# Attention output products of two steps issued together, on odd steps, with the probabilities of four steps kept

### What is the reference?

```python
def heads(W):                                  # 16 heads of 8 elements
    return (x @ W.T).reshape(B, S, 16, 8).transpose(0, 2, 1, 3)
q, k, v = (heads(Wq), heads(Wk), heads(Wv))
attn = jnp.einsum('bhqd,bhkd->bhqk', q, k) * 8 ** -0.5
band = jnp.abs(idx[:, None] - idx[None, :]) <= 128
attn = jax.nn.softmax(jnp.where(band, attn, -jnp.inf), axis=-1)
out = jnp.einsum('bhqk,bhkd->bhqd', attn, v)
return out.transpose(0, 2, 1, 3).reshape(B, S, 128) @ Wo.T
```

### What does the change do?

`weighted` is called on odd steps only, for two steps in order: the step three before and the one two before. The call at the first step after the feed-forward is left out as before, and the two steps whose products run inside the feed-forward stay there. The buffer for the probabilities has four places instead of three, one for each tile of a unit, packed to the true widths.

```diff
-    RING = 3
+    RING = QT
...
-        probs = sb("probs", [P, RING, 4, 3 * P])
+        probs = sb("probs", [P, 4 * sum(P * (q_tiles(kt)[1] - q_tiles(kt)[0]) for kt in range(QT))])
...
+        def probs_of(t):
+            width = [P * (hi - lo) for lo, hi in map(q_tiles, range(QT))]
+            kt = t % QT
+            o = 4 * sum(width[:kt])
+            return probs[:, o:o + 4 * width[kt]].rearrange("p (j q) -> p j q", j=4)
+
...
-                                          lhs_v(b, kt, g, j), probs[:, t % RING, j, 0:P * (hi - lo)],
+                                          lhs_v(b, kt, g, j), probs_of(t)[:, j, :],
...
-                if LAG <= t < STEPS + LAG and not FFN_AT <= t < FFN_AT + LAG:
+                if t % 2 and t > LAG and t != FFN_AT + 1:
+                    weighted(t - LAG - 1)
                     weighted(t - LAG)
...
-                nc.scalar.activation(probs[:, t % RING, j, 0:P * (hi - lo)], ps[:, st_bank(n), 0:P * (hi - lo)],
+                nc.scalar.activation(probs_of(t)[:, j, :], ps[:, st_bank(n), 0:P * (hi - lo)],
```

More of the change, by code:

```diff
@@ L1341, in mask @@
                 if kt > 0:
-                    v = probs[:, t % RING, :, 0:P]
+                    v = probs_of(t)[:, :, 0:P]
                     last = nc.gpsimd.affine_select(out=v, in_=v, compare_op=ALU.is_ge, fill=0.0, base=0,
@@ L1347, in mask @@
                 if kt < QT - 1:
-                    v = probs[:, t % RING, :, w - P:w]
+                    v = probs_of(t)[:, :, w - P:w]
                     nc.gpsimd.affine_select(out=v, in_=v, compare_op=ALU.is_ge, fill=0.0, base=0,
```

### What does the profiler show before the change?

One profiled execution on the slowest core, in us unless ns is written; L12 is line 12 of the kernel. 1 busy time (PEld: TensorE's weight loads), 2 busy tenths in 40 slices (PEclk: granted clock), 3 DMA queues, 4 the chain that ended last, 5 costly groups with the idle time before them and its releaser, 6 DMA issues.

```text
span 236.3 us, 5380 instructions
## 1 busy us (share of the span) xinstructions
PE 218.7 (93%) x1743; PEld 156.9 (66%) x1743; DVE 166.4 (70%) x424; ACT 172.2 (73%) x438; POOL 139.0 (59%) x186
## 2 busy tenths in 40 slices
PE   7689998898999799999999999998999999999973
PEld 7335774565666466776899999985677666675522
DVE  7887876798868987476777766765865776763403
ACT  8656477698777558777877877777787787788851
POOL 6699059543498889345055545565545957884550
PEclk9999999999999999999999999999999999999998
DMA  6999500861323936670011100106932110104101
GB/s 199 309 210 222 144 19 3 124 69 45 98 65 76 131 91 224 181 144 16 0 36 36 36 33 33 44 33 188 165 76 56 28 46 4 44 6 134 46 0 47
DMA packets 31513, 20.44 MB, mean 86 GB/s; under 512 B 13072, under 2 KB 28560, under 8 KB 31488
## 3 DMA queue, kind: packets, MB, share of 16 engines
q1 hardware_dynamic: 29728, 17.43, 32.5%
q0 software_dynamic: 1248, 2.57, 3.6%
q10 hardware_dynamic: 512, 0.13, 0.3%
HBM read 9.74 MB, written 5.13 MB: 63 GB/s over the span
## 4 chain that ended last, share of the span: by engine, by line
PE 69%; DVE 8%; ACT 6%; POOL 4%; DMA 4%; issue 4%; SPq 3%; ACTq 0%; DVEq 0%; POOLq 0%
PE ps L564 15%; PE ps L580 14%; PE ps L541 11%; PE ps L650 9%; PE ps L638 9%; SPq L417 3%; ACT probs L1145 3%; DMA qst<-mT 3%; PE ps L499 2%; PE ps L716 1%; PE ps L503 1%; POOL rstd L1376 1%; PE ps L617 1%; PE ps L656 1%; PE ps L515 1%
## 5 line engine op out<-in xcount | busy, mean ns | idle before, releaser
L1145 ACT ACTIVATE probs<-ps 128x256 f32<-128x256 f32 (+1 forms) x256 | 98.4, 445 | 36.0 <-PE ps L564 33.9
L814 DVE TENSOR_REDUCE mneg<-ps 128x1 f32<-128x320 f32 (+1 forms) x192 | 91.3, 528 | 29.3 <-PE ps L541 28.4
L564 PE MATMUL ps<-qst,kst 97*128 97x256 f32 (+1 forms) x256 | 87.7, 361 | 1.5 <-DMA qst<-mT 0.7
L564 PEld LDWEIGHTS ps<-qst,kst 97*128 97x128 f32 x256 | 47.2, 189 | 36.6 <-ACT probs L1145 20.6
L541 PE MATMUL ps<-kst,qst 96*128 96x320 f32 (+2 forms) x256 | 63.5, 299 | 1.8 <-DVE qst L996 0.8
L1343 POOL TENSOR_SCALAR_AFFINE_SELECT probs<-probs 128x512 f32<-128x512 f32 x48 | 31.3, 652 | 37.0 <-ACT probs L1145 36.4
L541 PEld LDWEIGHTS ps<-kst,qst 96*128 96x128 f32 x256 | 44.7, 190 | 6.7 <-DVE mneg L814 2.3
L580 PE MATMUL ps<-probs,vp 128*32 128x256 f32 (+1 forms) x512 | 47.3, 444 | 0.7 <-POOL probs L1349 0.5
L1349 POOL TENSOR_SCALAR_AFFINE_SELECT probs<-probs 128x512 f32<-128x512 f32 x48 | 31.2, 650 | 18.1 <-ACT probs L1145 18.1
L1354 POOL DMA_INDIRECT f_dram<-ysb,dest x23 | 22.5, 977 | 25.4 <-DVE ysb L925 25.4
L638 PE MATMUL ps<-zT,pool_ws 128*128 (+1 forms) x184 | 24.5, 276 | 0.3 <-ACT khl L1200 0.3
(11 more groups left out here) (144 smaller groups left out, 244.9 us busy)
## 6 DMA issues: line engine op xcount, KB each, us to landing
wall<-in_w_ffn_dram SPq DMA_DIRECT2D x8, 514.0 KB, 7.7
qst<-qhl SPq DMA_DIRECT2D x84, 32.0 KB
kst<-khl SPq DMA_DIRECT2D x9, 256.0 KB, 5.7
xn<-in_x_dram SPq DMA_DIRECT2D x8, 256.0 KB, 2.8
z_dram<-pool_ws SPq DMA_DIRECT2D x1, 1483.5 KB, 17.1
pool_ws<-z_dram SPq DMA_DIRECT2D x1, 1483.5 KB, 7.6
zrow<-f_dram SPq DMA_DIRECT2D x4, 256.0 KB, 3.5
wall<-in_b_dram SPq DMA_DIRECT2D x1, 512.0 KB, 3.7
```

What stands on the lines that cost most here:

```text
L564: nc.tensor.matmul(ps[:, st_bank(n), 0:P * (hi - lo)], kst[0:97, b % 2, g, P * kt:P * (kt + 1)], qst[0:97, u % QRING, P // QB * lo:P // QB ...
L814: nc.vector.tensor_reduce(dst, src, AX.X, ALU.max, negate=True).then_inc(s_max, 1)
L1145: nc.scalar.activation(probs[:, t % RING, j, 0:P * (hi - lo)], ps[:, st_bank(n), 0:P * (hi - lo)], ACT.Exp, scale=SCALE).then_inc(exp_done, 1)
```

### How long did it take before?

| what | before |
|---|---|
| time, median of 3 runs | 237.95 us (237.95 to 238.57) |
| the profiled execution's own time, and its span | 238.06 us, 236.3 us |
| granted TensorE clock, mean | 0.996 |
| TensorE matmul busy | 218.7 us (93%) |
| ScalarE busy | 172.2 us (73%) |
| VectorE busy | 166.4 us (70%) |
| GpSimd busy | 139.0 us (59%) |
| scores (L564), exponentials (L1145), output products (L580) | 87.7, 98.4, 47.3 us |
| chain that ended last: L564, L580, L541 | 15%, 14%, 11% |

### What was expected?

The prediction took TensorE to bound the kernel where the change acts. Of at most 11.4 us saved (30 pairs at 0.38 us), half was taken as lost, leaving about 5.7 us: 232.3 us, range 228.0 to 237.0.

### Faster or slower?

Slower: a run takes 1.4% more time than it did.

The changed kernel took 242.05 us (median of four runs, 240.98 to 244.69) against 238.26 us for the kernel before in the same session (237.95 to 239.13). The ratio is 1.0138, with a 95% interval of 1.0086 to 1.0190: the change made the kernel slower, by 1.4%, about 3.3 us. The profiled execution took 240.98 us, its span is 239.2 us.

A forecast was written before the change was run, and what follows sets the result against it.

The forecast's parts named there:

- merging saves 0.38 us a pair, 11.4 us in all: TensorE, output products: merging two steps' products saves 0.38 us in each of 30 pairs, 11.4 us at most.
- the delay on entering the products: TensorE, from a score to the output products: 0.35 us instead of 0.18, so about 0.17 us lost per cut.
- a fixed part of 0.21 us in each block: TensorE, output products: a straight line through 0.64 and 1.28 us gives 0.21 us fixed and 1.67 ns a column.
- nothing new would wait on the buffers or the lag: Attention steps: the extra half step of lag for even steps and the fourth buffer put no wait where there was none.
- half of the gain would be lost: Attention pairs: TensorE waits for a bank late in odd steps, ScalarE runs dry in the double block; about 5.7 us remain.
- The way to the other side: Eight-score burst: TensorE waits 0.45 us or more in 30 pairs, 13.5 us against 11.4; about 240 us; chance of slower 0.12.

The follow-up runs named there:

- its control: The kernel before with the exponentials alone cut to 128 columns, maxima whole, products once a step: 234.77 us, ratio 0.9840 to the kernel before.
- the merged kernel with cut work: The changed kernel with exponentials cut to 128 columns, row maxima over 64 and masks on 64 columns: 230.91 us, ratio 0.9684 to the kernel before.

### Why was the prediction wrong?

**The main cause.** Merging the output products makes TensorE issue eight scores and their maxima products without a break, faster than ScalarE and VectorE empty the three PSUM banks that each has, and then gives both nothing for 1.2 us. The late starts of TensorE in the attention steps grew from 20.5 to 33.8 us, 13.3 us, against about 11.5 us saved at the cuts, and the kernel went from 238.26 to 242.05 us. With exponentials over 128 columns and maxima over 64, so that both rings empty sooner, the same merge turned from 1.4% slower into about 1% faster (234.02 to 230.91 us).

**That merging saves 0.38 us a pair, 11.4 us in all: right in its sum.** It came from the delay on entering the products (0.17 us) and a fixed part of 0.21 us in each block. The entering is as forecast. From start to next score two blocks of 0.57 and 0.78 us became one of 1.22, so only 0.13 us are saved there: the 0.21 came from modelled ends, which reach past the start of the next score. A delay of 0.10 us on leaving a block, which the forecast did not have, makes up for it: 0.40 us in all. That the sum agrees is in part luck. The remainder of 11.5 us between lateness and length says the same. The Trainium skill, page "TensorEngine Tiling (Array Packing)", Key Properties, says that changing the tiling mode drains TensorE; the trace agrees that a change is paid for, with 0.17 us on entering and 0.10 us on leaving, but does not show the drain by itself.

**That nothing new would wait on the buffers or the lag: right for the buffers.** With the four packed buffers and the products put back to once a step, the kernel took 1.002 times the time before (0.9993 to 1.0048). The lag by itself was not tried. One new wait is in the trace: ScalarE, which copies a finished bank of output products, stood idle for them 1.9 us in five of its seven copies, and never before; what that costs is not shown. With both rings relieved the later products did not keep the merge from being faster.

**That half of the gain would be lost, about 5.7 us: this is the step that failed.** The mechanism was named (TensorE waits for a bank toward the end of an odd step, then ScalarE runs dry) and the trace shows it, with scores 0.40 to 0.46 us apart instead of 0.33. The size was not worked out but halved by judgement, and it measured 13.3 us, more than the whole gain. Late scores, the only part that the forecast had, make up 7.2 us of it (3.6 to 10.8). Two terms were missing. The ring of the maxima was not counted: its products started 2.2 us later in sum (8.0 to 10.2), and with the exponentials alone cut the merge was only level with its control (234.91 and 234.77 us). And the small tasks stand in order on TensorE: the transposes of finished maxima, reached early after a step without products, started 2.7 us later in sum (1.5 to 4.2 us), all of it in the first half, and other tasks 1.2 us later. At the transpose in step 5 the merge gained nothing, since it starts 16.31 us after the first score in both kernels; the products of the even step had run in that wait for free.

**The way to the other side, about 240 us at a wait of 0.45 us or more in each pair: the number came close, the mechanism in part.** 13.3 us over the 30 pairs that the change merged is 0.44 us each, against 11.5 us gained. But the waits that this rival had, for the banks of the burst, are 9.4 us at scores and maxima products, 0.31 us a pair and less than the gain; the 3.9 us at transposes and other tasks, which it did not have, carried the loss over it. Of the 2.9 us by which the two profiled spans differ (236.3 and 239.2), 1.8 us are this balance. The other 1.1 us are 0.6 us at the end, where step 63 and the end of the kernel lie 11.56 us apart instead of 10.95 (the last exponential ends 2.43 us after the start of step 63 instead of 1.82: the last burst leaves ScalarE behind), 0.4 us in the start-up, which the change does not touch, and 0.1 us around the feed-forward. A chance of 0.12 was little for a rival to which the forecast's own figures pointed: eight exponentials at 0.42 to 0.45 us are 3.4 us or more, eight scores with a maximum each at 0.33 us are 2.6 us, and this was not set against three banks. (Back to back an exponential of 384 columns measures 0.37 us from start to start, and a reduction over 320 columns for the maxima 0.40 us.)

**Average shares misled.** ScalarE at 73% and VectorE at 70% of the span seem to have room. Room on average is of use only if a ring is deep enough to carry work from the burst into the block; three banks carry three exponentials, about 1.2 us, and the block and its approach are longer (1.22 and 0.35 us). In the pair of steps 48 and 49 ScalarE stood idle 1.15 us and VectorE 1.30 us, on either side of a burst in which TensorE waited for them.

### What carries over to other kernels?

Putting two short breaks of the leading engine together saves the price of one, but doubles the burst between them; before doing it, compare what the followers do in one burst with what their buffers hold, not with their share of the span, and look whether a break that is taken away had filled a wait. Here the same merge cost 3.3 us with full work, was level with one follower relieved, and gained 2 to 3 us with both. Read such waits from the distances between starts, since a matmul that is held up can pass for busy.

### What did the runs show of the hardware?

TensorE's busy time was 218.7 us before and 218.4 after, although its output products fell by 6.2 us and it waited more: in this view a wait behind a matmul whose modelled end lies later does not show as idle. The Trainium skill, page "Perfetto Trace Analysis", Tensor Engine Instruction (MATMUL, LD_WEIGHTS), says that the profiler estimates a matmul's end from the instruction's size rather than observing the array drain; the trace agrees in so far as the idle time put down to the exponentials was 1.0 us, while the late starts of scores summed to 10.8 us.

A source that is read two or three times over by a stride of zero cost the output products nothing: 41.5 us busy for the 512 of them in the merged kernel with cut work, 41.1 us with whole probabilities.
